# Another order of score tiles and value rounds in the probability pass of an attention kernel

## The edit

In the second pass of each group, score tiles 2 to 5 are issued in a row. Value rounds 0 and 1 come behind tile 5, in a row, and ahead of tile 6. The last chunks of the plain products move from between rounds 2 and 3 to ahead of round 2, so that rounds 2 and 3 stand in a row too. No instruction is added or taken away, and the waits of each are the same.

```diff
                     prob_tile(g, 0)
                     prob_tile(g, 1)
                     beside_next((0, 1, 2, 1)[g])
-                    prob_tile(g, 2)
-                    prob_tile(g, 3)
+                    for t in range(2, 6):
+                        prob_tile(g, t)
                     weigh(g, 0)
-                    prob_tile(g, 4)
-                    prob_tile(g, 5)
                     weigh(g, 1)
                     prob_tile(g, 6)
                     spread_self(g)
                     prob_tile(g, 7)
+                    beside_next(2 if g == 2 else 1)
                     weigh(g, 2)
-                    beside_next(2 if g == 2 else 1)
                     weigh(g, 3)
```

## The computation

```python
x = x + einsum('bij,bjk->bik', T[steps - 1], x)                        # layer 0
x = x + einsum('bnh,boh->bno', x, weight[subject]) + bias[subject]     # layer 1
# layer 2: attention, 16 heads of 32; seq1 = x, seq2 = the side input
q = (seq2 + b_self) @ Wq + bq
k = concat([seq1 + b_prev, seq2 + b_self]) @ Wk + bk
v = concat([seq1, seq2]) @ Wv + bv
score_prev = where(mask, einsum('bhqd,bhkd->bhqk', q, k[:512]) * SCALE, -inf)
score_self = (q * k[512:]).sum(-1) * SCALE       # each query also sees its own row of seq2
w = softmax(concat([score_prev, score_self]))
attn = w[..., :-1] @ v[:512] + w[..., -1:] * v[512:]
x = x + attn @ Wo + bo
x = x + einsum('bti,bio->bto', x, W[cat]) + b[cat]                     # layer 3
```

## The kernel as it stood

| quantity | before |
| --- | --- |
| median time | 1450.88 us |
| profiled execution, its own time | 1450.59 us |
| its span in the trace | 1448.5 us |
| TensorE busy, share of the span | 1374.5 us (95%) |
| VectorE busy | 785.8 us (54%) |
| ScalarE busy | 584.2 us (40%) |
| GpSimd busy | 575.8 us (40%) |
| exponentials, ScalarE, 256 | 247.1 us, 1025 ns each |
| second-pass score products, TensorE, 512 | 172.2 us |
| value products, TensorE, 1024 | 137.6 us |
| chain that ended last, TensorE's share | 63% |
| chain that ended last, DMA's share | 16% |

### One profiled run, no edit

The page is one execution under the profiler, slowest core; times in us unless marked ns, Lnnn a source line. Parts: engine busy times, 40 slices in busy tenths (PEclk is TensorE's granted clock), DMA queues, the critical chain, the costliest instruction groups (busy, mean ns, idle before and its releaser), DMA issues.

```text
span 1448.5 us, 18892 instructions
## 1 busy us (share of the span) xinstructions
PE 1374.5 (95%) x6368; PEld 915.0 (63%) x6368; DVE 785.8 (54%) x1235; ACT 584.2 (40%) x855; POOL 575.8 (40%) x248
## 2 busy tenths in 40 slices
PE   6999999999999999999999999999999999999988
PEld 5666577555675657755577565766657666676635
DVE  4466643456445664456654566445753567535653
ACT  4344432335423453254342434433453344523442
POOL 4144540444504454046440563325523345414432
PEclk9999999899999999999999999999999999999979
DMA  6454423435334452345324552253623336332340
GB/s 210 149 196 129 155 102 91 136 110 161 116 90 138 124 159 101 111 147 141 118 96 141 150 188 75 107 146 95 195 94 117 118 89 201 105 101 88 120 142 29
DMA packets 76057, 184.00 MB, mean 127 GB/s; under 512 B 11807, under 2 KB 12063, under 8 KB 67504
## 3 DMA queue, kind: packets, MB, share of 16 engines
q1 hardware_dynamic: 76024, 183.57, 40.4%
HBM read 122.67 MB, written 60.87 MB: 127 GB/s over the span
## 4 chain that ended last, share of the span: by engine, by line
PE 63%; DMA 16%; DVE 12%; issue 3%; ACT 3%; POOL 1%; SPq 1%; DVEq 0%; ACTq 0%; POOLq 0%
PE gb L404 14%; PE gb L405 13%; PE gb L406 13%; DMA qst<-qk_rows 12%; PE sc L560 8%; DVE mx L1082 7%; DMA qk_rows<-qk_lo 3%; PE sc L576 3%; PE pv L615 3%; PE ms L633 3%; PE pv L586 2%; ACT probs L782 1%; PE pv L595 1%; DVE qk_lo L1072 1%; PE sc L404 1%
## 5 line engine op out<-in xcount | busy, mean ns | idle before, releaser
L942 POOL TENSOR_TENSOR probs<-probs 128x2048 f32<-128x2048 f32 x80 | 366.1, 4587 | 368.5 <-PE pv L615 366.6
L1082 DVE TENSOR_REDUCE mx<-sc 128x2 f32<-128x1024 f32 x256 | 313.3, 1224 | 175.7 <-PE sc L560 172.9
L782 ACT ACTIVATE probs<-sc 128x1024 f32<-128x1024 f32 x256 | 247.1, 1025 | 40.2 <-PE sc L576 39.4
L560 PE MATMUL sc<-kst,qst 97*128 97x512 f32 x512 | 177.2, 429 | 20.6 <-DMA qst<-qk_rows 18.1
L576 PE MATMUL sc<-qst,kst 101*128 101x512 f32 x512 | 172.2, 434 | 13.1 <-ACT probs L782 9.6
L939 POOL TENSOR_TENSOR qk_lo<-q_f,q_hi 128x512 fp32r<-128x512 f32 x32 | 41.2, 1287 | 350.8 <-ACT q_hi L736 326.2
L576 PEld LDWEIGHTS sc<-qst,kst 101*128 101x128 f32 x512 | 83.9, 191 | 117.5 <-ACT probs L782 98.2
L560 PEld LDWEIGHTS sc<-kst,qst 97*128 97x128 f32 x512 | 92.4, 197 | 91.5 <-issue 45.1
L615 PE MATMUL pv<-probs,v_sb 128*32 128x512 f32 x1024 | 137.6, 610 | 0.3 <-ACT probs L782 0.3
L751 ACT ACTIVATE vself<-gb 128x512 f32<-128x512 f32 x32 | 19.1, 598 | 199.5 <-PE gb L406 199.5
L926 POOL TENSOR_TENSOR qst<-raw,kst 128x512 fp32r<-128x512 f32 x32 | 41.7, 1322 | 119.0 <-ACT kst L726 119.0
(11 more groups left out here) (155 smaller groups left out, 2818.2 us busy)
## 6 DMA issues: line engine op xcount, KB each, us to landing
kst<-qk_rows SPq DMA_DIRECT2D x32, 768.0 KB
qst<-qk_rows SPq DMA_DIRECT2D x32, 768.0 KB
qk_rows<-q_hi SPq DMA_DIRECT2D x64, 256.0 KB, 2.3
qk_rows<-qk_lo SPq DMA_DIRECT2D x64, 256.0 KB, 2.0
qk_rows<-k_hi SPq DMA_DIRECT2D x64, 256.0 KB, 2.3
ts_s<-wo_parts SPq DMA_DIRECT2D x16, 1024.0 KB, 6.9
raw<-in_w_blk SPq DMA_DIRECT2D x36, 256.0 KB, 2.7
raw<-in_Tt SPq DMA_DIRECT2D x32, 256.0 KB, 3.3
```

Source lines behind the costliest of these rows:

```text
L560: mm = pe.matmul(sc[t % 2][:, j], qst[0:K_MAX, slot, h0 + j, cols(c)], kst[0:K_MAX, slot, h0 + j, :], start=True, stop=True)
L782: act.activation(probs[:, t // 2, 2 * (t % 2):2 * (t % 2) + 2], sc[t % 2][:, :, :], ACT.Exp).then_inc(probs_ready, 1)
L942: pool.tensor_tensor(probs[:, c], probs[:, c], probs[:, other], ALU.add).then_inc(ready, 1)
L1082: dve.tensor_reduce(mx[:, c, h0:h0 + 2], sc[t % 2][:, :, :], AX.X, ALU.max).then_inc(red_ready, 1)
```

## A guess before measuring

TensorE was taken to set the end, except where it waits for DMA after groups 0 and 1. Net +0.5 us for each of groups 2 and 3 over 8 batches gave 8 us, so 1458.9 us; predicted 1458 us, 1448 to 1467.

## On the chip

Change in run time: +0.72%.

The changed kernel takes 1462.74 us (median of 20 runs, 1458.6 to 1469.52) where the kernel before, beside it, takes 1454.65 us (median of 20, 1445.76 to 1464.47). The ratio is 1.0072, with a 95% interval of 1.0052 to 1.0092, which is 7.6 to 13.4 us; the two medians alone differ by 8.1 us.

A forecast was written before the change was run, and what follows sets the result against it.

The forecast's parts named there:

- Tile 5 would end no sooner without round 0 ahead of it: Second pass: tile 5 cannot start before ScalarE empties tile 3's bank, so moving round 0 away gains nothing there.
- The sign given for its waiting already: Group 2: tiles 4 and 5 take 1.47 us, where a tile that waits for nothing takes 0.46.
- The order alone would cost 0.5 us a group: Behind tile 5 all is about 1.0 us later; cheaper back-to-back rounds return about 0.5 us per group.
- What two rounds in a row give back: Value rounds: 0.90 us each in a row against 0.99 alone; with fewer product changes, about 0.5 us per group.
- The DMA wait would swallow the loss of groups 0 and 1: After groups 0 and 1 TensorE waits for DMA, 18.1 us in 19 waits, so their net loss is none.
- Net +0.5 us for group 3: Group 3: the output product follows on TensorE, so the delay is paid in full, 0.5 us net per batch.
- TensorE was taken to only wait longer in the pause: Ahead of tile 5, with round 0 moved away: TensorE only waits longer and tile 5 ends no sooner.
- a forecast of 8 us: Whole kernel: 8 batches x 2 x 0.5 us, from groups 2 and 3, is 8 us slower.
- The strongest rival that the prediction named: If ScalarE's gaps hold the groups, 0.4 us saved in each of 32; near 1438 us; chance 0.08 of over 1% faster.

## Review

### Why the prediction came near, and which step failed

The main cause of the slower time is the clock of TensorE. With value round 0 moved behind score tile 5, TensorE pauses up to 0.9 us ahead of tile 4, where it waits for ScalarE to empty a bank, and shortly after, in the second passes of groups 1 and 3, the granted clock falls to 0.50 (1.2 GHz) through tile 5 and most of rounds 0 and 1. Those passes then take 13.3 and 13.1 us (batch 4) against 11.3 before. With three products without use put into that pause, in groups 1 and 3 alone, the same order kept its clock there (but for group 3 of the last batch, which falls in the kernel before too), the passes took 11.8 us, and the time went from a ratio of 1.0072 to 0.9976 of the kernel before. Tile 4 started 4.39 us into the pass of group 3 with those products and without them, so it is not another start of the tiles that made the difference.

The Trainium skill, "TensorE: Matmul & The Clock Gate", section "A second HAM failure mode: psum-queue depth-cycling", tells of a kernel in which short pauses between groups of products make the clock swing between its two levels. The trace agrees: the clock stands at 0.50 or 1.00 here, with values between them only in stretches that hold both, and the pause ahead of the fall is 0.9 us.

Point by point:

- Tile 5 would end no sooner without round 0 ahead of it. Right for groups 1 to 3: in batch 4 it starts 5.30 us into the pass before and after, and in group 2, at the full clock, it is through after 5.96 us in both. In group 0 it starts at 4.61 us, not 4.97. The sign given for its waiting already was read across two views: the 1.47 us of tiles 4 and 5 stand against 1.19 us for two tiles that wait for nothing in the same view, and not against 0.46 us, which is a piece of the chain.
- The order alone would cost 0.5 us a group. Right where the clock held: group 2 takes 12.47 us against 11.98, and group 3, with the pause filled, 11.82 against 11.25. What two rounds in a row give back is less than assumed: a pair takes 1.85 us, 0.93 each and not 0.90, where two single ones take 1.98.
- The DMA wait would swallow the loss of groups 0 and 1. Mostly right for group 0, whose second passes lose 5.0 us over the batches while the gap to the next group shrinks by 3.4 us (two of these passes lost their clock). Wrong for group 1: its second passes lose 16.5 us, and the gap to the next group, 6.8 us in all before, was used up.
- Net +0.5 us for group 3. This is the step that failed: +1.8 us in batch 4, because TensorE was taken to only wait longer in the pause, as if waiting had no after-effect. The wait of 0.9 us does not make tile 5 start later; but the products behind it then run at half the clock and add 1.3 us in group 3 (13.08 against 11.82) and 1.5 us in group 1 (13.30 against 11.80).
- The first passes were not forecast to change. In fact those of groups 1 and 2 got 10.9 us shorter. In the kernel before the clock fell in 7 of these 16 passes, in six of them 2.3 to 3.0 us after TensorE's wait for DMA had ended; the later second passes shorten that wait, and 1 fall is left. That the wait brings these falls on was shown apart: with three products without use put into it in the kernel before, 1 of the 7 was left and the time was 0.8% shorter.

So it is luck that a forecast of 8 us met medians 8.1 us apart (1462.74 against 1454.65 us). Two terms were missed, with opposite signs: in the profiled executions the second passes lose 39.8 us where 0.5 us in each of 32 came to 16, and the gaps of groups 0 to 2 with the first passes give back 22.9 us where the DMA wait was to take up 8. The strongest rival that the prediction named, a gain of 0.4 us a group from fewer changes of operand kind, did show in size: with only the last chunks moved, each second pass was 0.2 to 0.4 us shorter, though that the changes of operand kind are the reason was not separated. But there the DMA wait grew from 18.1 to 26.8 us, falls of the clock in the first passes went from 7 to 10, and the time was 0.4% longer.

What stays open is which pause is followed by a fall. The second pass of group 2 pauses 0.76 us ahead of tile 4 and never falls; that of group 3 pauses 0.89 us in the first seven batches with the whole change and falls in all of them, and pauses as long with the first half alone (rounds 0 and 1 moved, the last chunks not) and falls in one. Group 0, with 0.65 us ahead of tile 2 and 0.2 ahead of tile 4, falls in 2 batches with the whole change and in 7 with the first half alone. Group 2 has six products between tiles 1 and 2, the others three or none; this was not varied by itself.

### What to carry to other kernels

When work that filled a wait is moved elsewhere, the cost is not only the wait: look at the granted clock in the microseconds behind it, stretch by stretch, since where the clock fell behind a pause of 0.9 us, the pass took 1.3 to 1.5 us more here. A short pause of TensorE is a good place for other work, and where there is none, even products whose result is thrown away can pay: 48 of them in the DMA waits of the kernel before made it 0.8% faster. And a stage made shorter ahead of a transfer that does not come sooner need not gain: with second passes 0.2 to 0.4 us shorter the DMA wait grew from 18.1 to 26.8 us, and the time was 0.4% longer.

### What the runs showed of the hardware that was not expected

- The clock falls after pauses that the list of waits shows as small: 35.3 us in 88 waits in the changed kernel, none over 0.9 us, came with 18 slowed second passes, against 1 before.
- The lower clock mostly begins behind the pause, not in it: in the kernel before a wait of TensorE for DMA ended at 452.84 us, and the clock was still 1.00 until 455.20 us. Of the 7 falls in the first passes of groups 1 and 2 six began 2.3 to 3.0 us behind the wait, and one 0.3 us behind it.
- One fall costs 1.2 to 1.6 us in most places: 12.33 against 11.12 us in a second pass of group 0, 13.08 against 11.82 us in one of group 3, 13.30 against 11.80 us in one of group 1, 18.48 against 16.90 us in a first pass. The longest costs more: a first pass of group 1 with a mean clock of 0.76 took 21.55 us.
- A pause and its length do not settle a fall by themselves: the same 0.89 us ahead of tile 4 in group 3 was followed by a fall in all of the first seven batches with the whole change and in one of them with rounds 0 and 1 moved alone, and in the kernel before a DMA wait of 0.73 us had a fall behind it where one of 1.22 us had none.
- Where a fall lies decides what it costs: with the change in groups 0 and 2 alone, 7 of the 8 second passes of group 0 fell and lost 11.3 us, and the DMA wait behind them shrank by 7.8 us.
